# Attention scores: three bf16 parts turned by DMA, or f32 transposes on TensorE with matmuls on 32-row tiles

## The chip, the core and the metric

The kernel runs on one core of one Trainium2 chip. The time is the device time of one execution in microseconds (us). The kernel before ran three times; its median is 323.96 us.

## What is computed

x has 2 batches of 1,024 tokens with 256 channels, all float32. The layer-normed x goes into an attention and into a spline network, and both are added to x:

```python
x = L0_attn_x
xn = _layernorm(x, axis=-1)
x = x + _L0_attn_ref(xn, ...) + _L0_ffn_ref(xn, ...)

# attention: H = 16 query heads, G = 4 key/value heads, D = 16 channels a head
q = _apply_rope(_rmsnorm((x @ Wq.T).reshape(b, t, H, D), q_norm_w), cos, sin)
k = _apply_rope(_rmsnorm((x @ Wk.T).reshape(b, t, G, D), k_norm_w), cos, sin)
v = (x @ Wv.T).reshape(b, t, G, D)
att = einsum('bhqd,bhkd->bhqk', q, k) / sqrt(D)       # each k head serves 4 q heads
att = where(causal, att, -inf)
att = softmax(50.0 * tanh(att / 50.0))
y = einsum('bhqk,bhkd->bhqd', att, v)  ...  @ Wo.T + bo
```

The spline network normalises once more, picks one of 64 tiles for each token from the signs of its channels, needs the least and greatest value of each tile's four channels over all tokens, and adds a piecewise linear function to four channels of each token.

## The kernel before

The 2,048 tokens are 16 query tiles (`NT`) of 128, eight a batch. A **unit** is one query tile against one key tile, for all 16 heads: `UNITS` lists 72 of them, for each query tile first the diagonal one, then the key tiles to its left (tile 0 has unit 0, tile 1 units 1 and 2, tile 2 units 3 to 5, tile 3 units 6 to 9, tile 4 begins with unit 10). A full unit is 2,048 columns on 128 partitions; a diagonal unit is packed into 1,536, since half of its upper half is masked.

For each unit TensorE (PE) writes the scores into PSUM (`score`), ScalarE (ACT) computes Tanh of them into `probs` in SBUF and then Exp in place, and PE multiplies with the values (`value`, three units later, `LAG`). The scores take four banks of PSUM, and there is one copy: scores of unit u+1 are written once the Tanh of unit u has ended. Values accumulate in `oacc` (two banks). The last two banks, `banks`, are a ring that all the small products share in turn (`USES`, `take`).

Everything else is a **task**: `PLAN` is a table written out by hand that says behind which unit each task runs, and in which order, and each engine walks through the same table and does its share of each task. Unit -1 is the phase before the first unit. The tasks that matter here: `norm_a`, `norm_b` (statistics, POOL's 1/std, normalising), `turn` (transpose of the normalised tile), `project` (queries, keys and values), `rope_a` (sums of squares on VectorE (DVE), cosine and in some groups sine products and RMS on POOL), `rope_b` (times 1/RMS). ACT does its Exp of unit u-1 behind the Tanh of unit u; for units in `EAGER` it does the Exp right behind its own Tanh.

Scores need f32 accuracy. Before, rotated queries and keys are split into three bf16 parts (`rope_split`, `rope_c`, lines 1036 to 1055, tile `parts`), and the parts are laid out (`rope_d`, line 1010, on ACT line 633 for tile 0) in `combos`, eight slots of 16 channels for each head: the slots of a query head hold parts 1, 2 and 3 so that one bf16 matmul over 128 rows sums all the products of parts that matter. Tiles 0 to 2 are then transposed by PE (`cross`, line 822) and copied out by ACT and DVE; tiles 3 to 15 are transposed by DMA from SP's queue (lines 411 and 414) into `qT` and `kT`. `score` for a full unit is four bf16 matmuls over 128 rows and 512 columns (line 718). A diagonal unit first writes the causal mask (line 726, four matmuls), and then for each key head one matmul of 256 columns and two half-width ones of 128 (lines 730, 733).

## Time and profile before

| | |
|---|---|
| median of 3 runs | 323.96 us (320.84 to 328.59) |
| the profiled execution's own time | 323.21 us |
| its span | 321.2 us |
| ACT busy | 255.7 us (80%) |
| PE busy (matmuls) | 263.0 us (82%) |
| DVE busy | 201.4 us (63%) |
| POOL busy | 165.9 us (52%) |
| mean granted clock of PE | 0.963 |
| chain that ended last, by engine | ACT 37%, PE 32%, issue 15%, DVE 9%, DMA 5% |
| DMA packets | 38,942, of them 35,506 under 512 B |

The span runs from the first to the last instruction; the own time adds what lies around it. Busy times of an engine are those in which at least one of its instructions is under way; matmuls overlap, so a busy PE is not one at its peak. A wait is the idle time before an instruction, with the instruction that ended it behind the arrow.

### The profile page before, as it was taken

Reading aid. Unit: us, or ns where it says so; the run is one execution under the profiler, and the core shown is the slowest. Engines: PE = TensorE matmul, PEld = TensorE weight load, DVE = VectorE, ACT = ScalarE, POOL = GpSimd, SP = SyncE. Lnnn points to the kernel's source line nnn. Section 1 sums busy time; section 2 is a strip of 40 time slices with the busy share of each in tenths; the row PEclk is TensorE's granted clock in tenths of the full one; section 3 lists DMA queues with packets and bytes.
Section 4 is the critical chain, followed back from the end, with each engine's and each line's share of the span. In section 5 each row is a group of like instructions: output and inputs, shape, how many; then the busy total and the mean of one; then the engine's idle time right before and its main releaser. Section 6 shows DMA issues by size and latency. Waiting matters only on the chain.

```text
span 321.2 us, 9466 instructions
## 1 busy us (share of the span) xinstructions
PE 263.0 (82%) x3925; PEld 167.7 (52%) x3966; DVE 201.4 (63%) x507; ACT 255.7 (80%) x164; POOL 165.9 (52%) x276
## 2 busy tenths in 40 slices
PE   7594778689789897799978998999897788887775
PEld 6272454346555564455645655666554455554453
DVE  2699687484835979568599477777624364805424
ACT  2331476479899999997999787977989999999970
POOL 5648205869892454562788859374302330055550
PEclk9987799969999999999999999999999999979998
DMA  7400013306200540443516400015200000000222
GB/s 255 157 4 3 1 22 18 70 15 122 43 2 0 85 87 6 88 89 67 92 18 88 88 2 2 2 37 90 48 2 3 2 2 2 2 2 3 108 80 78
DMA packets 38942, 15.13 MB, mean 47 GB/s; under 512 B 35506, under 2 KB 37620, under 8 KB 38900
## 3 DMA queue, kind: packets, MB, share of 16 engines
q1 hardware_dynamic: 37664, 13.51, 20.4%
q10 hardware_dynamic: 1236, 1.01, 1.0%
q8 instruction: 32, 0.52, 0.7%
q14 instruction: 10, 0.08, 0.1%
HBM read 3.24 MB, written 2.10 MB: 17 GB/s over the span
## 4 chain that ended last, share of the span: by engine, by line
ACT 37%; PE 32%; issue 15%; DVE 9%; DMA 5%; ACTq 1%; POOL 0%; DVEq 0%; POOLq 0%
ACT probs L663 22%; ACT probs L673 15%; PE oacc L757 6%; PE scores L718 4%; PE scores L726 4%; PE scores L730 4%; PE scores L733 4%; DMA xs<-x 2%; DMA qT<-combos 2%; PE bank L858 2%; PE bank L794 2%; DVE combos L1010 1%; PE bank L805 1%; PE bank L822 1%; PE bank L844 1%
## 5 line engine op out<-in xcount | busy, mean ns | idle before, releaser
L673 ACT ACTIVATE probs<-scores 128x2048 f32<-128x2048 f32 (+1 forms) x72 | 128.6, 1786 | 33.4 <-PE scores L733 22.1
L663 ACT ACTIVATE probs<-probs 128x2048 f32<-128x2048 f32 (+1 forms) x72 | 130.5, 1820 | 0.1
L718 PE MATMUL scores<-qT,kT 128*128 128x512 bf16 x183 | 50.2, 387 | 27.7 <-ACT probs L673 25.5
L757 PE MATMUL oacc<-probs,val 128*32 128x128 f32 x1792 | 62.1, 280 | 2.0 <-ACT probs L663 2.0
L757 PEld LDWEIGHTS oacc<-probs,val 128*32 128x32 f32 x1792 | 46.6, 111 | 22.5 <-issue 16.0
L718 PEld LDWEIGHTS scores<-qT,kT 128*128 128x128 bf16 x224 | 18.7, 99 | 47.5 <-ACT probs L673 31.8
L494 POOL TENSOR_TENSOR sq<-raw 128x640 f32<-128x640 f32 x6 | 8.0, 1333 | 40.7 <-DVE raw L1100 32.0
L1010 DVE COPY combos<-parts 128x768 bf16<-128x768 bf16 (+1 forms) x94 | 25.5, 332 | 0.0
L605 POOL TENSOR_TENSOR big<-chosen,delta 128x256 f32<-128x256 bf16 x16 | 9.3, 612 | 27.6 <-DVE delta L1267 27.6
L726 PE MATMUL scores<-causal_bf,idb 128*128 128x384 bf16 x64 | 13.8, 339 | 10.4 <-ACT probs L673 5.1
L580 POOL TENSOR_TENSOR big<-xn,chosen 128x1024 f32<-128x1024 f32 x4 | 8.2, 2038 | 22.4 <-DVE ysl L1201 12.5
L1152 DVE COPY oT<-oacc 128x512 f32<-128x512 f32 x16 | 11.0, 686 | 13.5 <-PE oacc L757 11.4
L504 POOL TENSOR_TENSOR rot<-raw,tab 128x512 f32<-128x512 f32 (+1 forms) x16 | 15.3, 978 | 6.9 <-ACT val L652 6.9
L730 PE MATMUL scores<-qT,kT 128*128 128x256 bf16 x64 | 18.9, 295 | 0.0
L858 PE MATMUL bank<-wo_sb,yT 128*128 128x256 f32 x64 | 18.1, 405 | 0.8 <-DVE yT L1169 0.6
L1163 DVE TENSOR_TENSOR osum<-bank,suffix 128x272 f32<-128x272 f32 x16 | 7.0, 440 | 18.1 <-PE bank L844 17.8
L573 POOL TENSOR_SCALAR xn<-xn,again 128x256 f32<-128x256 f32 x16 | 16.4, 1038 | 0.4
L1175 DVE TENSOR_TENSOR xs<-xs,bank 128x256 f32<-128x256 f32 x16 | 6.7, 419 | 15.5 <-PE bank L858 7.8
L733 PE MATMUL scores<-qT,kT 128*64 128x128 bf16 x128 | 16.4, 253 | 0.0
L1169 DVE COPY yT<-bank 128x256 f32<-128x256 f32 x16 | 6.7, 420 | 14.1 <-PE bank L850 14.1
L593 POOL TENSOR_TENSOR cand<-chosen,ends 128x256 f32<-128x256 bf16 x8 | 4.7, 613 | 20.5 <-DVE low L1221 14.9
L726 PEld LDWEIGHTS scores<-causal_bf,idb 128*128 128x128 bf16 x64 | 5.5, 98 | 16.7 <-issue 9.7
(176 smaller groups left out, 501.8 us busy)
## 6 DMA issues: line engine op xcount, KB each, us to landing
xs<-x SPq DMA_DIRECT2D x3, 512.0 KB, 7.5
out<-xs SPq DMA_DIRECT2D x3, 512.0 KB, 2.7
val_low<-val SPq DMA_DIRECT2D x16, 32.0 KB, 1.8
out<-xs SPq DMA_DIRECT2D x4, 128.0 KB, 2.0
wproj_sb<-wproj SPq DMA_DIRECT2D x1, 384.0 KB, 4.1
xs<-x SPq DMA_DIRECT2D x1, 256.0 KB, 3.4
xs<-x ACTq DMA_DIRECT2D x1, 256.0 KB, 7.7
wo_sb<-wo ACTq DMA_DIRECT2D x1, 256.0 KB, 7.0
```

The costliest lines, as they stand in the source:

```text
L504: last = POOL.tensor_tensor(rv[:, :, h0:h1], heads[:, :, h0:h1], cos, ALU.mult)
L573: ins = POOL.tensor_scalar(xn[:, t], xn[:, t], again[:, t:t + 1], None, ALU.mult)
L663: nc.scalar.activation(pr, pr, ACT.Exp, scale=SOFT_CAP).then_inc(exp_done, 1)
L673: nc.scalar.activation(used(probs[:, u % PRING], u), used(scores[:], u), ACT.Tanh, scale=SCORE_SCALE)\
L718: last = nc.tensor.matmul(scores[:, R * g:R * g + R, :], kT[:, kt, g, :], qT[:, s % QRING, R * g:R * g + R, :], start=True, stop=True)
L726: nc.tensor.matmul(bank[:, g, 0:PACK], idb[:], causal_bf[:], start=True, stop=False, skip_group_check=True)
L730: nc.tensor.matmul(hi[:, g], kT[:, kt, g, :], q[:, :, HALF:P], start=False, stop=False, skip_group_check=True)
L733: last = nc.tensor.matmul(lo[HALF * k:HALF * k + HALF, g], kT[:, kt, g, 0:HALF], q[:, R // 2 * k:R // 2 * k + R // 2, 0:HALF], start=False ...
L757: last = nc.tensor.matmul(acc, val[:, kt, g, :], probs[:, u % PRING, R * g + r, :], start=False, stop=(u == LAST[s]), skip_group_check=True)
L858: last = nc.tensor.matmul(bank[:, 0:C], yT[:, c], wo_sb[:, c], start=(c == 0), stop=(c == 1))
L1010: last = V.tensor_copy(c[:, h0:h1, places], v.broadcast_to([P, h1 - h0, count, D]))
L1152: V.tensor_copy(oT[:, s % ORING], oacc[:, s % 2]).then_inc(oacc_read, 1)
```

## The change

Queries and keys stay f32. `rope_b` now writes its product, times 1/RMS, into a padded tile `spread` [128, 2, 5, 4, 32]: four queries' blocks and one keys' block, in each of which the four key heads have 32 columns, 16 of them in use and 16 zero (written once by POOL). PE transposes those blocks in f32 (`cross` with four transposes, `cross_k` with one a tile), so that key head g lies on rows 32g to 32g+15. `score` then multiplies with f32 matmuls on row tiles: the four key heads on four different 32-row strips, each into its own bank. In a diagonal unit all four groups' 256-column matmuls stand together, and then the eight half-width ones, and the wait for queries and keys stands behind the causal matmuls. `rope_split`, `rope_c`, `rope_d`, the tiles `parts` and `combos`, and the DMA transposes are gone; the transposes' results are copied out of the shared banks by DVE (tile 0's queries by ACT; keys of tiles 0 and 1 go through `oacc`). `PLAN` is a new table with `rstd` as a task of its own, `EAGER` has 22 units for 8, and the first phase is another: tiles 2 and 3 of x are loaded third on SP's queue, the three large loads of x wait for them, and the six small loads that ACT's queue issued behind them are now on SP's; the sine products of the first group stand behind the RMS (`rope_n`).

```diff
@@ tiles
-        parts = sb("parts", [P, 3, 2, QKW], bf16)
-        combos = sb("combos", [P, 2, HG, SLOTS, D], bf16)
-        qT = sb("qT", [P, QRING, H, P], bf16)
-        kT = sb("kT", [P, NT, G, P], bf16)
+        spread = sb("spread", [P, 2, R + 1, G, ROW])
+        qT = sb("qT", [P, NT, R, P])
+        kT = sb("kT", [P, NT, P])
@@ SP's queue
             sp.dma_start(wproj_sb[:], wproj).then_inc(wproj_in, 16)
+            sp.dma_start(xs[:, 2:4], x[:, 2:4]).then_inc(x_in[1], 16)
+            sp.wait_ge(x_in[1], 16)
...
-                sp.wait_ge(combos_ready, t + 1)
...
-                    sp.dma_start_transpose(qT[:, t % QRING], combos[:, t % 2, 0:H].rearrange("p h s d -> p (h s d)"))\
-                        .then_inc(turned, 16)
-                    sp.wait_ge(turned, moved(t) - 16)
-                sp.dma_start_transpose(kT[:, t], combos[:, t % 2, H:HG].rearrange("p h s d -> p (h s d)"))\
-                    .then_inc(turned, 16)
@@ POOL, head_rms
+                if k == 1:
+                    pool.wait_ge(rot_ready, 1)
@@ PE, score
+                def crossed_in():
+
+                    if u == FIRST[s]:
+                        after(("cross", s))
+                        if s < HELD:
+                            pe.wait_ge(k_ready, s + 1)
+                        else:
+                            after(next(task for task in CROSS_K if task[1] <= s < task[1] + task[2]))
...
-                        last = nc.tensor.matmul(scores[:, R * g:R * g + R, :], kT[:, kt, g, :],
-                                                qT[:, s % QRING, R * g:R * g + R, :], start=True, stop=True)
+                        last = nc.tensor.matmul(scores[:, R * g:R * g + R, :], kT[rows_of(g), kt], qT[rows_of(g), s],
+                                                start=True, stop=True)
...
+                    crossed_in()
                     for g in range(G):
-                        q = qT[:, s % QRING, R * g:R * g + R]
-                        nc.tensor.matmul(hi[:, g], kT[:, kt, g, :], q[:, :, HALF:P], start=False, stop=False,
-                                         skip_group_check=True)
-                        for k in range(2):
-                            last = nc.tensor.matmul(lo[HALF * k:HALF * k + HALF, g], kT[:, kt, g, 0:HALF],
-                                                    q[:, R // 2 * k:R // 2 * k + R // 2, 0:HALF], start=False, stop=True,
-                                                    skip_group_check=True)
+                        nc.tensor.matmul(hi[:, g], kT[rows_of(g), kt], qT[rows_of(g), s, :, HALF:P],
+                                         start=False, stop=False, skip_group_check=True)
+                    for k in range(2):
+                        for g in range(G):
+                            last = nc.tensor.matmul(lo[HALF * k:HALF * k + HALF, g], kT[rows_of(g), kt, 0:HALF],
+                                                    qT[rows_of(g), s, R // 2 * k:R // 2 * k + R // 2, 0:HALF],
+                                                    start=False, stop=True, skip_group_check=True)
@@ PE, tasks
+                elif kind == "cross_k":
...
+                    held = oacc[:, 1, P * t0:P * t0 + P] if t0 < HELD else take(task)
+                    pe.wait_ge(rot_ready, t0 + n)
+                    for i in range(n):
+                        last = nc.tensor.transpose(held[:, P * i:P * i + P], spread[:, (t0 + i) % 2, R].rearrange("p g d -> p (g d)"), idn[:])
...
                 elif kind == "cross":
                     t = task[1]
+                    bank = take(task)
+                    pe.wait_ge(rot_ready, t + 1)
+                    for r in range(R):
+                        last = nc.tensor.transpose(bank[:, P * r:P * r + P], spread[:, t % 2, r].rearrange("p g d -> p (g d)"), idn[:])
+                    last.then_inc(filled, 1)
@@ DVE, rope_b
-                link(V.tensor_tensor(rall, rall, inv.rearrange("p (h o) -> p h o", o=1).broadcast_to([P, m, D]), ALU.mult))
+                    V.tensor_tensor(spread[:, t % 2, 0:R, :, 0:D].rearrange("p r g d -> p g r d"),
+                                    rall[:, HG * i:HG * i + H].rearrange("p (g r) d -> p g r d", g=G),
+                                    ib[:, HG * i:HG * i + H].rearrange("p (g r) d -> p g r d", g=G), ALU.mult)
+                    V.tensor_tensor(spread[:, t % 2, R, :, 0:D], rall[:, HG * i + H:HG * i + HG],
+                                    ib[:, HG * i + H:HG * i + HG], ALU.mult).then_inc(rot_ready, 1)
@@ constants
-REWARM = 20
+REWARM = 8
-EAGER = (3, 4, 9, 39, 43, 44, 45, 46)
+EAGER = (0, 1, 3, 4, 5, 6, 7, 8, 9, 29, 37, 38, 39, 41, 42, 43, 44, 45, 46, 68, 69, 70)
```

What the table does is seen in the order of instructions. On PE, from the matmuls that keep it warm at the end of the first phase to the scores of unit 0 (in each row the line, the tile written, the tiles read, and partitions x columns), before:

```order
L775 MATMUL bank<-masked 128x128 x20
L822 MATMUL oacc<-idb,combos 128x128 x16
L822 MATMUL bank<-idb,combos 128x128 x4
L726 MATMUL scores<-causal_bf,idb 128x384 x4
L730 MATMUL scores<-qT,kT 128x256
L733 MATMUL scores<-qT,kT 64x128 x2
L730 MATMUL scores<-qT,kT 128x256
L733 MATMUL scores<-qT,kT 64x128 x2
L730 MATMUL scores<-qT,kT 128x256
L733 MATMUL scores<-qT,kT 64x128 x2
L730 MATMUL scores<-qT,kT 128x256
L733 MATMUL scores<-qT,kT 64x128 x2
```

and with the change:

```order
L760 MATMUL bank<-masked 128x128 x8
L802 MATMUL oacc<-idn,spread 128x128
L809 MATMUL bank<-idn,spread 128x128 x4
L712 MATMUL scores<-causal_bf,idb 128x384 x4
L716 MATMUL scores<-qT,kT 128x256 x4
L720 MATMUL scores<-qT,kT 64x128 x8
```

Twenty transposes have become five, and the score matmuls of the four groups stand together by width.

On DVE, behind the `rope_b` products of the first tiles in the first phase, before (the end of tile 1's `rope_b`, then the split and layout of tile 0):

```order
L1028 TENSOR_TENSOR rot<-rot,ssq 128x320
L1036 CAST parts<-rot 128x320
L1038 TENSOR_TENSOR rot<-rot,parts 128x320
L988 TENSOR_REDUCE ssq<-sq 128x40
L1054 CAST parts<-rot 128x320
L1055 TENSOR_TENSOR parts<-rot,parts 128x320
L1010 COPY combos<-parts 128x16x48
L1010 COPY combos<-parts 128x4x3x16
L1010 COPY combos<-parts 128x16x32
L1010 COPY combos<-parts 128x4x2x16
```

and with the change (tile 0's `rope_b`, its keys' copy, then the sums of squares of tiles 2 and 3):

```order
L1000 TENSOR_TENSOR rot<-rot,tmp 128x320
L1005 RECIPROCAL ssq<-rms 128x20
L1014 TENSOR_TENSOR spread<-rot,ssq 128x4x4x16
L1017 TENSOR_TENSOR spread<-rot,ssq 128x4x16
L1087 COPY kT<-oacc 128x128
L967 TENSOR_REDUCE ssq<-sq 128x40
```

Nothing stands any more between the rotated tile and its transposes, and tile 1's `rope_b` has moved behind the sums of tiles 2 and 3.

## Rows read from the trace of the kernel before

**Rows 1.** Timeline of ACT, steady stretch: start us, us, engine, line, operation, tiles.

```profile
266.47 1.89 ACT L673 ACTIVATE probs<-scores 128x2048 f32<-128x2048 f32 x1
...
270.03 1.89 ACT L673 ACTIVATE probs<-scores 128x2048 f32<-128x2048 f32 x1
```

**Rows 2.** Timeline of ACT, Tanhs of units 0, 1, 2, 6 and 10.

```profile
33.55 1.45 ACT L673 ACTIVATE probs<-scores 128x1536 f32<-128x1536 f32 x1 [3.93 <-PE scores L733]
...
39.12 1.45 ACT L673 ACTIVATE probs<-scores 128x1536 f32<-128x1536 f32 x1 [2.42 <-PE scores L733]
...
41.84 1.87 ACT L673 ACTIVATE probs<-scores 128x2048 f32<-128x2048 f32 x1
...
65.41 1.45 ACT L673 ACTIVATE probs<-scores 128x1536 f32<-128x1536 f32 x1 [5.78 <-PE scores L733]
...
81.43 1.44 ACT L673 ACTIVATE probs<-scores 128x1536 f32<-128x1536 f32 x1
```

**Rows 3.** Waits of ACT: total us, times, longest.

```profile
ACT probs L673 <- PE scores L733: 22.1, 15, 5.8
ACT probs L673 <- PE scores L718: 11.2, 10, 2.6
```

**Rows 4.** Timeline of the opening, all engines.

```profile
11.48 0.22 ACT L652 COPY val<-scores 128x64 f32<-128x64 f32 x1
...
12.06 1.81 DVE L969 TENSOR_SCALAR xn<-xs,mv,rstd 128x256 f32<-128x256 f32 x2 [1.18 <-POOL rstd L486]
...
14.68 0.59 ACT L641 COPY xnT<-bank 128x512 f32<-128x512 f32 x1 [2.99 <-PE bank L788]
14.73 0.80 DVE L988 TENSOR_REDUCE ssq<-sq 128x40 f32<-128x640 f32 x1
...
18.57 0.49 DVE L1021 TENSOR_TENSOR rot<-rot,tmp 128x320 f32<-128x320 f32 x1
...
20.63 2.02 POOL L504 TENSOR_TENSOR rot<-raw,tab 128x512 f32<-128x512 f32 x2 [6.91 <-ACT val L652]
21.05 1.28 DVE L1036 CAST parts<-rot 128x320 bf16<-128x320 f32 x1
...
32.42 0.33 POOL L522 TENSOR_SCALAR rms<-rms 128x40 f32<-128x40 f32 x1
```

**Rows 5.** Timelines of PE, and of ACT for the last row.

```profile
48.57 0.81 PE L805 MATMUL bank<-wproj_sb,xnT 128*128 128x384 f32 x2
49.22 0.81 PE L794 MATMUL bank<-wproj_sb,xnT 128*128 128x384 f32 x2
...
96.29 0.81 PE L726 MATMUL scores<-causal_bf,idb 128*128 128x384 bf16 x4 [0.54 <-ACT probs L673]
...
261.71 1.04 PE L718 MATMUL scores<-qT,kT 128*128 128x512 bf16 x4 [0.78 <-ACT probs L673]
262.68 1.08 PE L757 MATMUL oacc<-probs,val 128*32 128x128 f32 x32
...
98.61 1.45 ACT L673 ACTIVATE probs<-scores 128x1536 f32<-128x1536 f32 x1 [0.66 <-PE scores L733]
```

**Rows 6.** Timeline of PE, value matmuls on the upper and lower row half.

```profile
47.24 0.25 PE L768 MATMUL oacc<-probs,val 64*32 64x64 f32 x2
47.26 0.25 PE L768 MATMUL oacc<-probs,val_low 64*32 64x64 f32 x2
```

**Rows 7.** Chain of waits before unit 6: start us, us, what.

```profile
54.07 5.64 DMA qT<-combos
```

**Rows 8.** Costliest groups: busy, mean ns, idle before.

```profile
L1010 DVE COPY combos<-parts 128x768 bf16<-128x768 bf16 (+1 forms) x94 | 25.5, 332 | 0.0
```

**Rows 9.** Timeline of PE behind the last Exp.

```profile
311.50 1.63 PE L757 MATMUL oacc<-probs,val 128*32 128x128 f32 x32 [0.72 <-ACT probs L663]
313.06 0.69 PE L850 MATMUL bank<-idn,y 128*128 128x128 f32 x2
```

**Rows 10.** By stretch: busy us of PE, PEld, DVE, ACT, POOL; PE clock.

```profile
66.00:120.00 54.00, 47.62 (x746) 29.30 (x750) 35.49 (x97) 50.89 (x30) 36.00 (x57) 0.97 0.29 52
```

More of the change, by code:

```diff
@@ L174 @@
-    62: [("grid_c",), ("pick", 3), ("out_project", 12), ("drain", 14), ("pick_add", 3)],
-    66: [("pick", 0)],
-    67: [("pick_add", 0), ("out_norm", 13)],
+    -1: [("norm_a", 0, 2), ("rstd", 0, 2), ("tables",), ("norm_b", 0, 2), ("turn", 0, 1), ("turn", 1, 1),
+        ("norm_a", 2, 2), ("project", 0), ("rstd", 2, 2), ("project", 1), ("norm_b", 2, 2), ("turn", 2, 2),
+        ("rope_a", 0, 2), ("project", 2), ("causal",), ("rope_n", 0, 2), ("rope_b", 0, 1), ("project", 3),
+        ("cross_k", 0, 1), ("cross", 0), ("rope_a", 2, 2)],
@@ new lines @@
+    7: [("rope_b", 4, 2), ("cross_k", 4, 2), ("norm_b", 8, 4), ("drain", 2), ("sums", 0)],
+    8: [("turn", 8, 2), ("rope_a", 6, 2)],
+    9: [("cross", 4), ("suffix", 0, 0), ("norm_a", 12, 4)],
+    10: [("cross", 5)],
+    11: [("out_norm", 0), ("suffix", 0, 1)],
+    12: [("rope_b", 6, 2), ("base_a", 0), ("out_turn", 0), ("out_norm", 1)],
+    13: [("rstd", 12, 4), ("cross_k", 6, 2), ("out_project", 0)],
+    14: [("out_turn", 1), ("out_norm", 2)],
+    15: [("cross", 6), ("out_project", 1)],
@@ new lines @@
+    26: [("norm_b", 12, 4), ("out_turn", 3), ("cross", 9), ("turn", 12, 2)],
+    27: [("project_a", 12), ("base_a", 3), ("rope_b", 10, 2), ("project", 12), ("out_norm", 4)],
+    28: [("out_project", 3), ("drain", 5), ("cross_k", 10, 2)],
+    29: [("base_b", 3), ("cross", 10), ("project_a", 13), ("project", 13), ("turn", 14, 2), ("drain", 6),
+        ("rope_a", 12, 2)],
+    30: [("out_turn", 4), ("project_a", 14), ("project", 14)],
+    31: [("out_project", 4), ("out_norm", 5)],
+    32: [("out_turn", 5), ("cross", 11), ("rope_b", 12, 2)],
@@ L188 @@
            "extremes", "grid_a", "pick")
-USES = [t for t in TASKS if t[0] in IN_PSUM and not (t[0] == "project" and t[1] < EARLY)]
+USES = [t for t in TASKS if t[0] in IN_PSUM and not (t[0] == "project" and t[1] < EARLY)
+        and not (t[0] == "cross_k" and t[1] < HELD)]
 STATS = [t for t in TASKS if t[0] == "norm_a"]
@@ L370, in projected, with unrotated, group, rows_of @@
                 engine.wait_ge(read, use(("project", t)) + 1)
-        def moved(t):
-            return 16 + 32 * (t - CROSSED + 1)
+        def unrotated(engine, rope):
+            engine.wait_ge(rot_ready, rope[1] + rope[2])
+        def group(t0):
+            k = next(k for k, (_, a, n) in enumerate(ROPES) if a <= t0 < a + n)
+            return k, t0 - ROPES[k][1]
+        def rows_of(g):
+            return slice(ROW * g, ROW * g + D)
         def packed(t):
```

373 lines of the change are left out of this document (141 added, 232 removed).

## The prediction

> **What bounds the kernel now.** I read the parts of the page first (busy time by engine, the chain of waits), then the timeline of ScalarE, then its waits, then the opening on every engine, then TensorE around three kinds of block. The reader is to see three things.
>
> First, the loop is ScalarE's. A unit (one query tile against one key tile) is one Tanh and one Exp over 2,048 columns, and between two Tanhs with no wait lie 270.03 - 266.47 = 3.56 us [rows 1]. A diagonal unit has 1,536 columns: 41.84 - 39.12 = 2.72 us [rows 2] (Tanh 1.35, Exp 1.37). The loop has 56 of the one and 16 of the other: 56 x 3.56 + 16 x 2.72 = 243 us that no step of this change touches.
>
> Second, the rest is not evenly spread. The first Tanh starts at 33.55, unit 6 (the diagonal of query tile 3) at 65.41 after a wait of 5.78, unit 10 (tile 4) at 81.43 [rows 2]. ScalarE waits for scores 22.1 + 11.2 us, more than a third of it before unit 6 [rows 2, 3]. From unit 10 to the end of the last Exp, 311.50 [rows 9], are 230 us, of which 12 x 2.72 + 50 x 3.56 = 211 are work and 19 waits and restarts.
>
> Third, PE has a cover of one Exp, 1.8 us: the scores PSUM has one copy, so the next unit's scores are computed between the end of a Tanh and the end of the Exp behind it. A full unit takes 1.04 us [rows 5] and hides. A diagonal one runs from 96.29 until the Tanh at 98.61, 2.3 us, and sticks out by 0.66 [rows 5]; nine Tanhs after unit 10 show 0.56 to 0.77 of this kind, one of them stands there.
>
> **The change, part by part.** The sum is made against the profiled execution (span 321.2, its own time 323.2, so 2.0 lie around the span; the median of the runs shown is 324.0, 0.2% above it).
>
> *First Tanh.* Before, squares of tiles 0 and 1 were read at 11.70 but their reduction started at 14.73, behind norm_b of tiles 2 and 3 (12.06, 1.81 us) and the sine products [rows 4]. Tiles 2 and 3 of x now come third on SP's queue with the large loads held back behind them, and rstd and norm_b come ahead of the projection's end, so I let the reduction start at 11.8 (bounds: 14.7, if x lands no earlier; 11.7, when the squares are there). Reduction and Newton steps: 18.57 - 14.73 = 3.8; the sine products, moved behind them, 1.0 (they lay between 13.8 and 14.7); rope_b of a tile (21.05 - 18.57)/2 = 1.24 [rows 4], plus 0.3 because its product is now two. That gives 18.1. Then five f32 transposes: an f32 record of 384 columns takes (49.22 - 48.57)/2 = 0.325 us [rows 5], 0.85 ns a column, so 128 columns 0.11 and five with their latency 0.9. ScalarE's copy of 512 columns 0.59 [rows 4]; the causal matmuls run beside it, since the wait for the queries now stands behind them. Then 1.1 us of score matmuls (below). First Tanh at **21** (24, if x is not earlier; 22 to 23, if PE is at the lower clock). Gone is what lay between 21.05 and 33.55 [rows 4, 2]: splitting into three bf16 parts, laying them out, 20 transposes, three copies.
>
> *Units 1 to 3.* Tile 1: rope_b, five transposes and two copies end near 23, the Tanh of unit 0 at 22.4, so unit 1 starts at 24.0, unit 2 behind the Exp at 26.8. Unit 3 needs tile 2, whose RMS is POOL's: 20.63 to 32.75, 12.1 us before [rows 4]. POOL now starts it when rope_b of tile 0 is done, 18.1, and ends at 30.2. Then rope_b of two tiles (2.3, since the keys of both cross together), norm_b 1.4 to 1.8, two copies 1.1, the scores 1.1: unit 3 at **36**. So the stall that goes at the start partly comes back here: ScalarE waits some 7 us. This is what is late next.
>
> *Units 3 to 10.* Unit 6 waited for SP's queue: combos written, then a queries' transpose of 5.64 us and the keys' [rows 7]. That goes, with its 27 DMA transposes, and SP's queue keeps only the val_low moves. Tile 3 is rotated by 33 and copied by 42. Unit 4 starts two Exps and a Tanh after unit 3 (40.5), unit 6 at 47.6, unit 10 at 47.6 + 2.72 + 3 x 3.56 = **61.0**. Tile 4 must be there: project 5 ends near 38, POOL takes 12.1 and sq 1.3, rope_b, transposes and copies 4: 56, so it is, with 5 us to spare. Unit 10 comes 20.4 us earlier.
>
> *Score matmuls, full unit.* Before, four bf16 matmuls of 512 columns over all 128 rows; now four f32 ones in four different 32-row strips. No such operation is in the trace. Bounds: if nothing overlaps, 4 x 512 columns x 2 records x 0.85 ns = 3.5 us; if the four strips run together, 2 x 0.43 = 0.87. The nearest rows are the value matmuls: 32 f32 records of 128 columns would take 3.5 us in a row and start to end in 1.08 [rows 5], four column strips at once; and matmuls on rows 0 to 63 and 64 to 127 start 0.02 us apart, faster than one of them could stream [rows 6]. I take 1.0 with latency: as before, and hidden under the Exp. The Trainium skill (TensorE: Matmul & The Clock Gate, Part 3) gives 3.07 times, not 4, for four row strips of 512 columns; by it the block would be an estimated 1.15 us, still hidden.
>
> *Score matmuls, diagonal.* The causal part keeps its 0.65. Before, full-width and half-width matmuls alternated by group; now four of 256 columns go together (0.43) and then eight of 128 (0.22): 0.65 + 0.65 + 0.3 for latency and changes of shape = 1.6, under 1.8. The nine waits of 0.66 go, and as much of two longer ones: -7.2. Not below that, as the rest of these waits is not the scores' own.
>
> *EAGER.* The table grows from 8 to 22 units. ScalarE's work stays, but at each end of an eager stretch a Tanh follows a Tanh with no Exp between and the score block lies open, 1.2 us. After unit 10 there were three ends, now five: +2.4.
>
> *PE's new work.* 16 x 5 transposes, 9 us over the loop; the copies out of the two shared banks put 23 more turns into a ring that was passed by 20 others. PE has room (busy 47.6 of 54 us in a full stretch, [rows 10], much of it the overlap of weight loads and drains), and I put one late block down at +1.0 in all.
>
> *VectorE, POOL, DMA.* VectorE loses 25.5 us of laying [rows 8] and about as much of casts and subtractions, and gets 14 us of copies: costs nothing, it isn't what ScalarE waits for; the cover is ScalarE's own work. The memset of spread falls into POOL's idle time before 5.4.
>
> *The end.* From 311.50 to 321.2, 9.7 us; out_turn 14 (0.69, [rows 9]) now stands ahead of the last value block: 9.0.
>
> *Sum:* 61.0 + 230.1 - 7.2 + 2.4 + 1.0 = 287.3 for the last Exp, + 9.0 = 296.3, + 2.0 = **298**.
>
> **The rivals.**
>
> *Half kept.* The same mechanism with the high ends: first Tanh at 24, POOL's chain 15 instead of 12 (+3 at unit 3), 0.5 us for each of 12 transposed tiles that PE fits in late (+6). 298 + 12 = 310. For it: PE was busy 47.6 of 54 us after 66 [rows 10]; my chain has no slack at unit 3. Against: VectorE is freed.
>
> *Strips in order (slower).* The two passes of an f32 matmul use the same strip. If TensorE starts matmuls strictly in program order and each f32 matmul's passes stand together, pass two of group 0 holds up group 1: 5 x 0.43 = 2.15 us a block instead of 0.87. Place: the scores of all 72 units; it decides once the block is over 1.8. Each full unit waits 0.5 more, 28 us; a diagonal block gets 0.65 + 5 x 0.21 + about 0.9, 2.7, so 16 x 0.9 = 14 more. 298 + 28 + 14 = 340, more where PE is the bound besides, to 360. The Trainium skill states this order (same page and part: matmuls are strict in start and end). Against: the value matmuls are f32 too, and 32 records in 1.08 us can't be reached if the passes of each strip hold up the next (17 x 0.11 = 1.9) [rows 5].
>
> *Strips do not overlap, the change does not do what it says (slower).* 3.5 us a block: 56 x (3.5 + 1.0) + 16 x (4 + 1.2) of PE plus some 90 of other work, 425 us. Against: rows 5 and 6. For: the rows share only columns or halves, never four row strips into four banks.
>
> *A cold clock (slower).* If strips of 16 live rows hold PE at 1.2 GHz, every block doubles: scores 1.9, values 2.0, and PE bounds the loop at some 340 or more. Against: value matmuls with 32 live columns kept it at 0.97 of 2.4 GHz between 66 and 120 [rows 10].
>
> **How the numbers follow.** Forecast 0.60 (own range 289 to 305), half kept 0.22 (305 to 317), strips in order 0.08, no overlap 0.04, cold clock 0.04, and 0.02 for a mix that ends near no change. The range 288 to 314 takes in the first and most of the second; it leaves out the slower cases and the last piece. A difference under 2% can't be told from none here (the three runs before span 320.8 to 328.6). Faster by over 2% (under 317.5): 0.81; within 2%: 0.05; slower: 0.14.
>
> **What would show it.** First Tanh near 21 and unit 3 near 36 with its wait on the scores whose releaser is POOL's RMS; unit 6 near 48 without a wait; unit 10 near 61; score records of four strips starting within 0.1 us and a full block of about 1 us; diagonal Tanhs after unit 10 without their 0.66; no DMA transposes; VectorE near 165 us busy. Wrong would be: score blocks over 1.8 us; a granted clock under 0.9 in the loop; unit 10 after 68; more than 20 us of waits after unit 10.

## The result and the profile after

The changed kernel takes 312.12 us (median of four runs, 309.81 to 314.46) against 323.05 for the kernel before (four runs, 320.84 to 328.59). The ratio is 0.966, interval 0.956 to 0.976. (Ratios here and below leave out, as slow, every execution more than 1.5% above the fastest of its kernel; medians and ranges hold all.) I had forecast 298: the sign is right and the time lies inside the range, but the gain is 11 us where I had worked out 26.

From the page of the profiled execution (312.28 us, span 310.1, mean granted clock 0.96): busy times, granted clock by slice, DMA packets, and the chain that ended last by engine:

```profile
span 310.1 us, 10136 instructions
PE 272.2 (88%) x4382; PEld 166.7 (54%) x4382; DVE 173.9 (56%) x413; ACT 256.1 (83%) x161; POOL 160.6 (52%) x279
PEclk9998699999999999999999999999999989999677
DMA packets 4287, 6.50 MB, mean 21 GB/s; under 512 B 850, under 2 KB 2964, under 8 KB 4244
PE 51%; ACT 33%; DVE 6%; issue 4%; POOL 4%; DMA 1%; ACTq 0%; DVEq 0%; POOLq 0%
```

ScalarE is as busy as before (256.1 to 255.7), DMA packets fell from 38,942 to 4,287, VectorE lost 27.5 us. PE is what grew: 88% busy, and first in the chain. The clock row is the one to remember: the `86` of the fourth and fifth slices, the 8 of the 33rd and the `677` at the end are stretches in which the granted clock is at the lower of its two levels, 1.2 GHz instead of 2.4, for a part of the slice.

The Tanhs that answer to [rows 2], from the timeline of ScalarE (start us, us, engine, line, operation, tiles, and the idle time ahead with what ended it): units 0, 3, 4, 5, 6, 10 and 15, and then the last unit with its Exp.

```profile
22.14 1.45 ACT L661 ACTIVATE probs<-scores 128x1536 f32<-128x1536 f32 x1 [1.28 <-PE scores L720]
...
37.61 1.45 ACT L661 ACTIVATE probs<-scores 128x1536 f32<-128x1536 f32 x1 [6.91 <-PE scores L720]
...
43.08 1.88 ACT L661 ACTIVATE probs<-scores 128x2048 f32<-128x2048 f32 x1 [0.85 <-PE scores L706]
...
48.43 1.88 ACT L661 ACTIVATE probs<-scores 128x2048 f32<-128x2048 f32 x1 [1.53 <-PE scores L706]
...
52.40 1.45 ACT L661 ACTIVATE probs<-scores 128x1536 f32<-128x1536 f32 x1 [0.15 <-PE scores L720]
...
66.83 1.45 ACT L661 ACTIVATE probs<-scores 128x1536 f32<-128x1536 f32 x1 [0.15 <-PE scores L720]
...
84.24 1.45 ACT L661 ACTIVATE probs<-scores 128x1536 f32<-128x1536 f32 x1 [0.30 <-PE scores L720]
...
294.12 1.88 ACT L661 ACTIVATE probs<-scores 128x2048 f32<-128x2048 f32 x1 [0.94 <-PE scores L706]
296.03 1.91 ACT L650 ACTIVATE probs<-probs 128x2048 f32<-128x2048 f32 x1
```

Laid beside my sum:

| us from the span's start | before | forecast | after |
|---|---|---|---|
| first Tanh | 33.55 | 21 | 22.14 |
| unit 3 | 46.77 | 36 | 37.61 |
| unit 6 | 65.41 | 47.6 | 52.40 |
| unit 10 | 81.43 | 61.0 | 66.83 |
| end of the last Exp | 311.45 | 287.3 | 297.94 |
| last Exp to the end | 9.8 | 9.0 | 12.2 |

The span is 13.8 us longer than forecast: 5.8 arise before unit 10, 4.8 between it and the last Exp, 3.2 behind it.

**Before unit 10.** PE between the score blocks of units 3, 4 and 5 (timeline of PE):

```profile
38.59 0.91 PE L779 MATMUL bank<-wproj_sb,xnT 128*128 128x384 f32 x2
...
41.28 0.60 PE L773 MATMUL bank<-idn,xn 128*128 128x128 f32 x4
41.81 1.14 PE L706 MATMUL scores<-qT,kT 16*128 16x512 f32 x8
...
46.32 0.91 PE L779 MATMUL bank<-wproj_sb,xnT 128*128 128x384 f32 x2 [0.28 <-DVE raw L1057]
47.16 1.14 PE L706 MATMUL scores<-qT,kT 16*128 16x512 f32 x8
```

A full unit's block of four strips takes 1.14 us, eight records, as wished. But the block of unit 4 starts only at 41.81, behind four projection halves (38.59 to 41.3) and the turn of tiles 6 and 7, although unit 3's Tanh ended at 39.06. I had laid out these units by ScalarE's work alone.

**The diagonal block** (timeline of PE, unit 15), which answers to the causal row of [rows 5]:

```profile
82.20 0.82 PE L712 MATMUL scores<-causal_bf,idb 128*128 128x384 bf16 x4 [0.24 <-ACT probs L661]
82.96 0.71 PE L716 MATMUL scores<-qT,kT 16*128 16x256 f32 x8
83.60 0.47 PE L720 MATMUL scores<-qT,kT 16*64 16x128 f32 x16
```

Its start to the Tanh at 84.24 is 2.04 us, where I had 1.6 and before showed 2.3. The wait of such a Tanh fell from 0.66 to 0.30, and did not vanish.

**The end**, PE's timeline and then busy time by stretch (PE, PEld, DVE, ACT, POOL; the third number from the end is the granted clock):

```profile
291.91 2.09 PE L706 MATMUL scores<-qT,kT 16*128 16x512 f32 x8
293.92 1.94 PE L742 MATMUL oacc<-probs,val 128*32 128x128 f32 x32
295.79 2.08 PE L845 MATMUL bank<-wo_sb,yT 128*128 128x256 f32 x4
297.80 2.43 PE L742 MATMUL oacc<-probs,val 128*32 128x128 f32 x64
```

```profile
220.00:270.00 50.00, 42.05 (x792) 25.18 (x792) 23.57 (x61) 47.74 (x29) 9.05 (x13) 0.97 0.01 2
...
270.00:300.00 30.00, 26.09 (x412) 16.27 (x400) 12.18 (x26) 26.90 (x16) 17.70 (x19) 0.83 0.11 42
...
288.50:298.70 10.20, 10.20 (x112) 6.50 (x112) 2.35 (x7) 8.43 (x5) 4.63 (x5) 0.50 0.14 53
```

From 288.5 to 298.7, and again from 305.6, the clock is at 1.2 GHz; a shorter fall, 247.5 to 250.9, stands earlier in the loop. A score block takes 2.09 us for 1.14 and a value block 1.94 for 1.08: PE arrives at the last Exp with the value blocks of two units still to do (x64). PE had been busy 84% of the stretch from 220 to 270. The last idle time ahead of the fall is 0.98 us, before the score block at 287.58. Longer ones (1.20 us before the block at 121.39, 1.41 before that at 245.64) stand in the loop too, the first of them with no fall near it.

### The profile page after: what moved, and what is told of

The parts are those of the page before. It is cut to its first block, busy times and chain, and to the rows that moved or that the text cites. A ratio compares the mean times of both kernels' runs of the same rounds, so it can differ in the third digit from the quotient of the medians.

```text
span 310.1 us, 10136 instructions
## 1 busy us (share of the span) xinstructions
PE 272.2 (88%) x4382; PEld 166.7 (54%) x4382; DVE 173.9 (56%) x413; ACT 256.1 (83%) x161; POOL 160.6 (52%) x279
## 2 busy tenths in 40 slices
DMA packets 4287, 6.50 MB, mean 21 GB/s; under 512 B 850, under 2 KB 2964, under 8 KB 4244
## 4 chain that ended last, share of the span: by engine, by line
PE 51%; ACT 33%; DVE 6%; issue 4%; POOL 4%; DMA 1%; ACTq 0%; DVEq 0%; POOLq 0%
ACT probs L661 22%; ACT probs L650 11%; PE scores L706 11%; PE oacc L742 9%; PE bank L845 5%; PE scores L712 3%; PE bank L779 3%; PE scores L716 3%; PE scores L720 2%; PE bank L831 2%; PE oacc L745 2%; PE oacc L753 1%; PE bank L790 1%; PE bank L852 1%; DMA xs<-x 1%
## 5 line engine op out<-in xcount | busy, mean ns | idle before, releaser
L706 PE MATMUL scores<-qT,kT 16*128 16x512 f32 x448 | 65.1, 651 | 16.4 <-ACT probs L661 16.3
L742 PEld LDWEIGHTS oacc<-probs,val 128*32 128x32 f32 x1792 | 47.1, 112 | 36.2 <-issue 28.8
L706 PEld LDWEIGHTS scores<-qT,kT 16*128 16x128 f32 x448 | 17.9, 187 | 29.7 <-ACT probs L661 24.9
L845 PE MATMUL bank<-wo_sb,yT 128*128 128x256 f32 x64 | 20.5, 449 | 0.6 <-DVE yT L1124 0.6
L510 POOL TENSOR_TENSOR rot<-raw,tab 128x512 f32<-128x512 f32 (+3 forms) x18 | 14.0, 801 | 5.1 <-DVE spread L1017 3.8
L579 POOL TENSOR_SCALAR xn<-xn,again 128x256 f32<-128x256 f32 x16 | 15.1, 958 | 0.4
L1091 DVE COPY qT<-bank 128x512 f32<-128x512 f32 x15 | 10.3, 690 | 8.1 <-PE bank L809 7.9
L845 PEld LDWEIGHTS bank<-wo_sb,yT 128*128 128x128 f32 x64 | 12.3, 213 | 4.5 <-issue 2.1
L1122 DVE TENSOR_TENSOR y<-osum,oinv 128x256 f32<-128x256 f32 x16 | 14.0, 874 | 0.6
L745 PEld LDWEIGHTS oacc<-probs,val 128*32 128x32 f32 x512 | 7.9, 109 | 10.4 <-issue 8.1
L599 POOL TENSOR_TENSOR cand<-chosen,ends 128x256 f32<-128x256 bf16 x8 | 4.7, 613 | 13.8 <-DVE low L1176 7.4
```

The lines of the kernel that those rows point to most:

```text
L510: last = POOL.tensor_tensor(rv[:, i, h0:h1], heads[:, i, h0:h1], cos, ALU.mult)
L579: ins = POOL.tensor_scalar(xn[:, t], xn[:, t], again[:, t:t + 1], None, ALU.mult)
L706: last = nc.tensor.matmul(scores[:, R * g:R * g + R, :], kT[rows_of(g), kt], qT[rows_of(g), s], start=True, stop=True)
L742: last = nc.tensor.matmul(acc, val[:, kt, g, :], probs[:, u % PRING, R * g + r, :], start=False, stop=(u == LAST[s]), skip_group_check=True)
L745: nc.tensor.matmul(acc[:, HALF:P], val[:, kt, g, :], hi[:, g, r], start=(g == 0), stop=(u == LAST[s]), skip_group_check=True)
L845: last = nc.tensor.matmul(bank[:, 0:C], yT[:, c], wo_sb[:, c], start=(c == 0), stop=(c == 1))
```

## The experiments

**The theories.** A: the block runs on four strips at once, and the missing time is PE's order of tasks before unit 10 plus the many small ends of eager stretches. B: PE's total work has become the bound. C: the clock falls because of what the score matmuls are, f32 on 16 live rows, not because PE idles. Each run is compared with the kernel before on the same chip. The x runs were made on one chip, the y and z runs on another and the w runs on a third, so a small difference between these groups says little. `y1_change_again` is the change itself, run again as a measure for y and z.

### One strip for all heads

All four key heads read the rows of head 0. The scores are then those of one key head only; all else is the same.

```diff
-                    return slice(ROW * g, ROW * g + D)
+                    return slice(0, D)
```

> The changed kernel, but all four key heads' score matmuls read rows 0 to 15, so they share one 32-row strip; the scores of key heads 1 to 3 are therefore not theirs, the instructions are as many and as large. Theory A (the four strips run side by side, which is why a block of eight f32 records of 512 columns took 1.14 us): side by side is gone, a full block takes 8 x 0.43 = 3.4 us, and with 1.0 us of values PE bounds the loop; 56 x 4.6 + 16 x 5 + other work of PE, 400 us or more. Theory B (the strips matter little, an f32 matmul of 16 rows is cheap for another reason): within 10 us of 312.

Measured: 721.47 us (before 325.25), span 719.2, mean clock 0.604. PE's timeline, at the upper and at the lower level, and a stretch of the loop:

```profile
62.11 3.69 PE L706 MATMUL scores<-qT,kT 16*128 16x512 f32 x8
...
312.33 7.19 PE L706 MATMUL scores<-qT,kT 16*128 16x512 f32 x8
```

```profile
300.00:420.00 120.00, 119.86 (x727) 67.27 (x730) 28.43 (x64) 39.35 (x24) 34.48 (x71) 0.59 0.01 2
```

On one strip the block takes 3.69 us, eight records 0.43 apart: overlapping four strips is worth 3.69 / 1.14 = 3.2 times. The Trainium skill (TensorE: Matmul & The Clock Gate, Part 3) gives 3.07 times, and my side estimate by it, 1.15 us, is what the row shows. The total, however, was far above what A had expected. The last row says why: PE is busy 119.86 of 120 us, and the granted clock is 0.59. For most of the stretch it stands at 1.2 GHz with next to no idle time, and a block takes 7.19 us. (The Trainium skill, TensorE: Matmul & The Clock Gate, Part 1, has activity release the throttle; here busy time alone doesn't, and the row decides.) What PE did before the clock fell fits too: between 180 and 220 us it fell four times, near 183.5, 190.5, 200.5 and 217.5, each time inside a score block that had begun at the upper level (179.66, 187.64, 196.80, 214.14). This run turned the question from A to C. It changes two things at once, though: 16 live rows, and one strip for all heads.

### More work for PE

```diff
-                    for r in range(R):
+                    for r in [*range(R), *range(R)] if t >= 2 else range(R):
```

> The changed kernel with the four f32 query transposes of tiles 2 to 15 done twice (14 x 4 x 0.11 = 6.3 us more of PE, nothing else). Theory A (ScalarE bounds the loop; PE is late only at some units, where its tasks stand between two score blocks): one or two of the 14 places are late, +1 to +2.5 us. Theory B (PE is now the bound, which is where the forecast gain went): all of it shows, +5 to +6.5 us.

309.57 us (309.32 to 318.69), ratio 0.954 (0.945 to 0.963). B's 5 to 6.5 us are not reached: 14 tiles' transposes done twice, some 6 us of PE, cost about 3 us when spans at the same clock are compared (307.1 to 307.4 at 0.97 to 0.98, against 304.0 and 304.6 below, on another chip), a little more than A had. In the longest execution, the profiled one, the clock was at the lower level from 264 to 299.

### Extra matmuls towards the end

Behind the tasks of units 56 to 71, two dummy matmuls over all 128 rows into a bank of the ring.

```diff
+                if 56 <= u < 72:
+                    n = len([t for t in USES if any(t in PLAN.get(v, ()) for v in range(-1, u + 1))])
+                    pe.wait_ge(read, n - 1)
+                    for _ in range(2):
+                        nc.tensor.matmul(banks[n % 2][:, 0:P], masked[:], masked[:], start=True, stop=True)
```

> The changed kernel with two dummy f32 matmuls of 128 columns (0.44 us) behind PE's tasks of each of the units 56 to 71, into the free one of the two shared banks. Theory A (PE's clock was at half between 247.5 and 250.9 and between 288.5 and 298.7 of the span because PE had idled 0.6 to 1.4 us a unit; this cost the wait of 1.5 before unit 60, that of 1.1 before unit 71 and some 2.4 in the tail): the clock stays up until the last Exp, 3 to 5 us less. Theory B (the clock does not depend on this idle time, or the dummies make PE late): no gain, 0 to +3 us.

308.70 us (308.49 to 309.33), ratio 0.952 (0.945 to 0.959), clock 0.981, at the upper level from 35.5 until 302.2. The last Exp ends at 296.65 and 9.9 us are left. The fall near the end did not come, as A had it. That the kernel is faster with useless work in it is not shown: the interval overlaps that of the change (0.956 to 0.976) and of its repetition below. The dummies take their own toll: 0.99 us of wait before unit 57 where 0.30 stood, 0.65 before unit 63 where none stood.

### Every unit eager

```diff
-EAGER = (0, 1, 3, 4, 5, 6, 7, 8, 9, 29, 37, 38, 39, 41, 42, 43, 44, 45, 46, 68, 69, 70)
+EAGER = tuple(range(72))
```

> The changed kernel with EAGER for all 72 units: each Exp right behind its own Tanh, no Tanh behind a Tanh. Theory A (an Exp behind its own Tanh starts 0.13 to 0.15 us later than behind another; a Tanh behind a Tanh lays the score block open, 1.4 to 2.1 us): 50 more eager units cost 50 x 0.14 = +7, the five open blocks (1.4, 1.4, 2.0, 2.1 and the one before unit 3, which stays) give back about 6; the waits of diagonal units stay: between -1 and +2 us. Theory B (the 0.14 is noise): -6 us.

317.81 us (310.22 to 326.07), ratio 0.962 (0.948 to 0.977), profiled span 308.0. The four open blocks after unit 10 (Tanh behind Tanh: waits of 1.32, 1.33, 1.86 and 1.99 us in the change) are gone. But full units now take 3.71 us from Tanh to Tanh where 3.56 stood, so the 0.14 is real; and waits for PE grew, to 1.48 us before unit 39 (0.25 in the change) and 1.03 before unit 43 (0.43). From unit 10 to unit 54, ahead of any fall of the clock in either loop, this run takes 165.1 us and the change 162.7. So making every unit eager gains nothing.

### The change again, and its parts

> The changed kernel as it is, for comparison on the same chip as the next three: 309 to 315 us, 0.966 of the kernel before; its spread comes from when PE's clock falls near the end.

310.06 us (306.34 to 318.26), ratio 0.959 (0.951 to 0.966). The profiled execution has the upper level from 36.5 to 302.7, and a span of 304.0. A stretch of it, then the Tanh of unit 60 in it and in the profile of the change above:

```profile
270.00:304.00 34.00, 24.94 (x428) 15.61 (x428) 15.70 (x34) 25.17 (x15) 16.23 (x16) 0.98 0.17 64
```

```profile
250.42 1.87 ACT L661 ACTIVATE probs<-scores 128x2048 f32<-128x2048 f32 x1
...
252.02 1.88 ACT L661 ACTIVATE probs<-scores 128x2048 f32<-128x2048 f32 x1 [1.44 <-PE scores L706]
```

The Tanhs of units 3 to 59 start within 0.07 us of each other in the two profiles. They part by 1.5 us at unit 60, behind the first one's short fall (247.5 to 250.9), and by 1.0 more at unit 71, in its long one. Here the last Exp ends at 295.27, and 8.7 us are left. The same kernel thus shows what the clock costs it: 310.1 - 304.0 = 6.1 us between two executions. Idle time does not tell them apart: the 0.98 us ahead of the long fall stand in this profile too, before the score block at 285.96, and no fall follows. Its other executions, too, follow the clock: span 304.6 at 0.981, 307.8 at 0.960, 313.5 at 0.928, 316.0 at 0.923.

Old order of the loads (tiles 2 and 3 of x, with the six small loads, back on ACT's queue, and no wait of SP):

> The changed kernel with the old order of loads: x of tiles 2 and 3 on ACT's queue behind three others, the six small loads behind it, and the large loads of x with nothing held back. Theory A (the early landing of x of tiles 2 and 3 is what let the first sums of squares start at 12.2 and not behind norm_b): x lands near 9.8, norm_b of tiles 2 and 3 ends near 13, and the first Tanh, unit 3 and the end come 1 to 3 us later. Theory B (the opening is bound by something else, or the gain is lost at unit 3): within 0.5 us.

310.43 us, ratio 0.963 (0.957 to 0.969). As A had it, x's tiles 2 and 3 are read at 9.84 (7.79 in the profile of the change), the first reduction runs at 13.09 (12.21), and unit 3 comes at 39.47 for 37.58. The medians can't tell it from the change, because executions of y1 lost time to the clock; by the profiled ones the new loads are worth 1.9 us at unit 3, some of which may be the clock's (lower level until 44 here, until 36.5 in y1). At equal clocks the spans differ by less: 305.5 for 304.6 at 0.981.

RMS of the tiles 2 and 3 on VectorE instead of POOL:

> The changed kernel with the RMS of tiles 2 and 3 (14 small operations, 5.4 us on POOL) done by VectorE behind the queries' copy of tile 1. Theory A (the wait of 7.0 us before unit 3 is POOL's chain for tiles 2 and 3, and VectorE is idle for 4.4 of it): RMS ready near 28.5 instead of 30.7, unit 3 some 2 us earlier, and the end too, 1.5 to 2.5. Theory B (behind it something else is due at once, so the gain is taken back before unit 10): less than 0.5.

306.76 us, ratio 0.954 (0.947 to 0.960). The RMS is ready at 27.87 for 30.27 in y1, yet unit 3 starts at 37.39 for 37.58. Two things stand between. On VectorE the statistics of four further tiles come first (27.91 to 29.7). And PE had the lower level from 20.5 to 41.0, so the score block of unit 3 took 3.4 us (33.97 to the Tanh at 37.39) where 2.0 is its length at the upper one. At high clocks a gain of about 1 us is left: spans of 303.0 to 303.6 at 0.982 to 0.987, where y1 has 304.6 at 0.981.

PE's tasks of tiles 6 and 7 moved to later units:

```diff
-    3: [("drain", 0), ("project_a", 4), ("project", 4), ("project_a", 5), ("project", 5), ("turn", 6, 2)],
-    4: [("project_a", 6), ("rope_a", 4, 2), ("project", 6), ("cross", 3), ("splines",), ("norm_a", 8, 4),
-        ("slopes",), ("drain", 1), ("project_a", 7)],
-    6: [("rstd", 8, 4), ("project", 7)],
+    3: [("drain", 0), ("project_a", 4), ("project", 4), ("project_a", 5), ("project", 5)],
+    4: [("cross", 3), ("turn", 6, 2), ("rope_a", 4, 2), ("splines",), ("norm_a", 8, 4),
+        ("slopes",), ("drain", 1)],
+    5: [("project_a", 6), ("project", 6)],
+    6: [("rstd", 8, 4), ("project_a", 7), ("project", 7)],
```

> The changed kernel with PE's tasks around units 3 to 6 in another order: turn of tiles 6 and 7 and the projections of tiles 6 and 7 each one or two units later, cross of tile 3 first in unit 4. Theory A (the waits of 0.95 before unit 4 and 1.64 before unit 5 are PE's own work of 3.2 us and more between two score blocks, which I had not laid out): unit 4's wait falls by 0.5 to 0.6 and unit 5's by 1 or more, the end 1 to 2 us earlier. Theory B (the tasks are late again one unit on, since the sum of PE's work there is more than ScalarE's): less than 0.5.

320.2 us (310.48 to 321.38), no gain. At the place A spoke of it was right: waits before units 4 and 5 are 0.41 and none, and unit 6 is at 50.78 for 52.37. Then the clock falls twice (57.3 to 67.5, 84.6 to 94.8), and unit 14 waits 5.85 us. Ahead of its scores PE transposes the keys of tiles 6 and 7, and ahead of them it idles 4.3 us: it waits last for a copy on VectorE (line 1125, at 84.87) that stands behind the products of those two tiles, and these stand beside long ones on POOL (timeline, both engines; the last two rows are the second tile's):

```profile
77.18 5.05 POOL L565 TENSOR_TENSOR xs<-xs,xn 128x1024 f32<-128x1024 f32 x2
...
79.93 2.38 DVE L1018 TENSOR_TENSOR spread<-rot,ssq 128x64 f32<-128x64 f32 x1
...
82.31 2.55 POOL L569 TENSOR_TENSOR xs<-xs,vec 128x1024 f32<-128x1024 f32 x1
82.57 2.37 DVE L1018 TENSOR_TENSOR spread<-rot,ssq 128x64 f32<-128x64 f32 x1
```

Both times the short product ends 0.08 us behind POOL's long one (82.31 behind 82.23, 84.94 behind 84.86). The second fall of the clock follows right on that idle time of PE (81.1 to 85.3). Five of the six executions took 319.0 to 321.4 us at mean clocks of 0.928 to 0.945, the sixth 310.48 at 0.954; what the move itself gives or costs can't be read from them.

### Live rows

The strips now take all 32 of their rows, 16 of which are zeros: the same sums, the same number of matmuls and columns.

```diff
-                    return slice(ROW * g, ROW * g + D)
+                    return slice(ROW * g, ROW * g + ROW)
```

> The changed kernel with all 32 rows of each strip in the score matmuls, instead of the 16 that hold a head; the other 16 are zeros that the padded transposes write anyway, so the sums are the same. Theory A (PE's clock falls in the loop because a matmul with 16 live rows in a strip counts for little as activity: with all heads on one strip PE was never idle and still ran at 0.60): more live rows keep the clock up, granted clock 0.98 against 0.96, no fall after unit 10 before the last Exp, 3 to 6 us less than the changed kernel's median and a narrower spread. Theory B (the rows named don't count, or only non-zero data does, or the falls come from idle time alone): same clock, same time within 1 us.

306.27 us (305.86 to 306.63), ratio 0.952 (0.948 to 0.957). Costliest groups and a stretch:

```profile
L706 PE MATMUL scores<-qT,kT 32*128 32x512 f32 x448 | 63.9, 640 | 17.2 <-ACT probs L661 17.1
```

```profile
270.00:300.00 30.00, 23.84 (x424) 14.93 (x424) 15.03 (x33) 25.25 (x15) 16.30 (x16) 1.00 0.18 68
```

This is the test of C. A record's time doesn't change (640 to 651 ns), PE is even less busy here (23.84 for 26.09 of 30 us), and the clock reads 1.00 where it was 0.83. All executions are at 0.976 to 0.986, within 0.8 us of each other, where y1's were 12 us apart; of y1's four at a clock of 0.96 or more (306.34 to 310.13 us), three are longer than the longest here. Only the live rows differ. Over all runs the picture is the same: with 16 rows on four strips, and the regrouped diagonal, seven of nine profiled executions fell to the lower level between unit 10 and the last Exp, each for 3 to 34 us in all; with 32 rows none of five did. Rows are not all there is to the clock: the kernel before, with 128 rows, showed 0.947 to 0.979 beside these runs, and its profile has such a fall too (281 to 285).

With it, the RMS on VectorE and one dummy matmul behind units 58 to 71:

> 32 rows, the RMS of tiles 2 and 3 on VectorE, and one dummy matmul (0.22 us) behind PE's tasks of units 58 to 71. Theory A: the three add up, 303 to 305 us. Theory B (rows don't count): as the next one.

305.97 us, ratio 0.951 (0.946 to 0.955), short of A's 303 to 305: no gain over the 32 rows alone is shown. The same with 16 rows:

> As the kernel before this one, with 16 rows. Theory A: 305 to 308 us, the part of the clock's falls before unit 58 stays. Theory B: equal to the kernel with 32 rows.

308.73 us (306.29 to 311.94), ratio 0.958 (0.953 to 0.964). Its clocks are 0.940 to 0.976, its twin's 0.971 to 0.986, and its profiled execution fell to the lower level between 259.2 and 279.7, which its twin's did not: the rows are what holds the clock, and one dummy a unit is no substitute.

### The diagonal block by key head again

The half-width matmuls go back into the loop over the key heads, as the kernel before had them; strips and f32 stay.

> The changed kernel with the old order in a diagonal unit: for each key head its 256-column matmul and then its two half-width ones. Theory A (standing together by width is what shortened the diagonal block from 2.3 to 2.0 us, by fewer changes of shape and by strips side by side): the block gets 1 us longer or more, each of the 12 diagonal Tanhs after unit 9 waits 1 more, +10 to +14 us. Theory B (PE reorders across strips by itself, the order hardly matters): below +2 us.

415.62 us, ratio 1.289 (1.280 to 1.298). Two of its key heads in PE's timeline:

```profile
213.55 0.69 PE L716 MATMUL scores<-qT,kT 16*128 16x256 f32 x2
214.17 0.43 PE L719 MATMUL scores<-qT,kT 16*64 16x128 f32 x4
```

A key head now takes 0.99 us (213.55 to 214.54, where the next starts), and four at that pace 4.0, against 1.04 for all four when they stand together by width. The diagonal Tanhs wait up to 8.8 us and the mean clock is 0.779. I had expected 10 to 14 us and got 105 between the medians; with the clock moving along, these runs don't split the two. What they show is that the regrouping by width is not tidiness: it is what makes the f32 block fit.

### A better version

All three on top of the 32 rows, each holding the one before: the first half of tile 7's projection moved from unit 4 to unit 5; unit 2 added to `EAGER`; the RMS of tiles 2 and 3 on VectorE.

> 32 rows in each strip, and the first half of tile 7's projection one unit later (behind unit 5's scores instead of ahead of them). Theory A (the wait of 1.64 before unit 5 is PE's work between the score blocks of units 4 and 5): that wait falls by about 1.1, unit 6, unit 10 and the end come 1 us earlier. Theory B (it is given back behind it): the end within 0.3 us.

> As the one before, and EAGER also for unit 2, so that its Exp runs in the wait of 7 us before unit 3. Theory A (units 3 to 5 are PE's, so ScalarE's 1.8 us less show only in part): unit 4 waits 1.8 more for its scores, no gain there, below 0.5 us in all. Theory B (ScalarE's work is what counts there, as in my forecast): 1.8 us earlier.

> As the one before, and the RMS of tiles 2 and 3 on VectorE. Theory A: unit 3 near 36 instead of 37.6, and all that follows as much earlier; 302.5 to 304.5 us, below both kernels. Theory B (what follows is bound by another chain): same as the one before within 0.5.

| | median | ratio | unit 3 | unit 6 | unit 10 | last Exp ends | span |
|---|---|---|---|---|---|---|---|
| 32 rows (z1) | 306.27 | 0.952 | 37.65 | 52.44 | 66.87 | 295.35 | 304.1 |
| + w1 | 306.30 | 0.953 | 36.88 | 50.48 | 65.09 | 294.76 | 303.5 |
| + w2 | 306.53 | 0.955 | 36.97 | 50.57 | 65.19 | 294.89 | 303.7 |
| + w3 | 304.85 | 0.949 | 36.15 | 49.75 | 64.38 | 294.11 | 302.9 |

Moving one projection half took the wait before unit 5 from 1.53 to 0.34 and gains 1.2 us between units 3 and 6. (The other 0.8 by which w1 leads at unit 6 was there at unit 3, where the two kernels don't differ yet.) 1.04 of it is given back in a new wait before unit 14, and the median shows no gain, as B had it. Unit 2 eager frees 1.8 us of ScalarE ahead of unit 4, and that wait grows from 0.85 to 2.50: PE's order decides there, not ScalarE's. The RMS is ready 2.7 us earlier (27.20 for 29.93), but statistics of four further tiles stand behind it on VectorE until 28.97, and unit 3 comes only 0.8 earlier, with 4.30 us of wait left:

```profile
36.15 1.45 ACT L662 ACTIVATE probs<-scores 128x1536 f32<-128x1536 f32 x1 [4.30 <-PE scores L721]
```

The last one is the best here: 304.85 us (304.51 to 307.15), interval 0.944 to 0.955, faster than the kernel before by 5% and 7 us under the change as measured. Its interval lies below that of the first measurement of the change (0.956 to 0.976) and overlaps that of the repetition (0.951 to 0.966).

## Why the prediction was right in sign and wrong in size

The mechanism came about: four strips at once, no splitting, no DMA transposes, an earlier start. The gain fell short by more than half, by two steps above all. The sum put the granted clock at nothing, and its fall cost the profiled execution 6.1 us. And units 3 to 10 were laid out by ScalarE alone, where PE was late for 2.5 us. Three smaller ones follow: restarts behind eager units, the diagonal block, and the opening.

**First Tanh** (forecast 21, measured 22.14). The sum over x's earlier arrival was sound: the reduction ran at 12.21 (I had 11.8), and at 13.09 with the old loads. From there to the sine products I had 3.8 us and it took 4.7. Three of VectorE's small operations took 0.35 to 0.59 us where the same ones had taken 0.2.

**Unit 3** (36; 37.61). The named wait came, 6.91 us for my 7, and behind POOL's RMS. The opening of VectorE shows the hand-over:

```profile
30.39 0.33 POOL L528 TENSOR_SCALAR rms<-rms 128x40 f32<-128x40 f32 x1
...
30.82 0.28 DVE L1005 RECIPROCAL ssq<-rms 128x20 f32<-128x20 f32 x1 [4.41 <-POOL rms L528]
```

POOL's chain ended at 30.72, 0.5 us later than forecast. What stands behind it took 6.9 us for my 5.8, and there the granted clock was at its lower level, from 29 to 36: the causal part alone took 1.11 us (35.27 to 36.38) for 0.76.

**Units 3 to 10** failed. "Unit 4 starts two Exps and a Tanh after unit 3, unit 6 at 47.6" laid out ScalarE alone, in a stretch where PE had projections, turns and value blocks between two score blocks. The waits for PE before units 4, 5 and 6 are 0.85 + 1.53 + 0.15 = 2.5 us, of the 3.2 that arose up to unit 6. w1 and y4 moved those tasks and the waits shrank; w2 freed ScalarE and nothing was gained. The rest of the 3.2, and the 1.0 more to unit 10, stand where ScalarE hardly waits (0.15 before unit 10): units 3 to 9 are eager, and such a unit takes 3.71 us (59.17 to 62.88) for my 3.56.

**Full score block** (1.0; 1.14, hidden) was right in mechanism, and *strips do not overlap* is refuted: on one strip it is 3.69. *Strips in order* falls too. In the block at 86.47 the first four records start within 0.03 us of each other, and the four of the second pass follow together 0.5 us later, so the passes of one strip don't hold up the next.

**Diagonal block** (1.6; 2.04, over the cover of 1.8) failed in size. The causal part takes 0.76 for 0.65, the 256-column matmuls 0.64, the half-width ones 0.40, and 0.24 pass before the Tanh. The waits of diagonal Tanhs behind unit 10 fell from 8.3 to 4.2 us, so they gave back 4.1 instead of 7.2.

**EAGER** came out by luck in one half and stood in no term in the other. Open blocks behind unit 10 cost 1.13 + 1.13 + 1.88 us before and 1.32 + 1.33 + 1.86 + 1.99 in y1: 2.4 more, as forecast, but by four blocks of 1.3 to 2.0 us, where I had five of 1.2 (behind unit 70 only the last unit follows, without a wait). The other half: an Exp right behind its own Tanh starts later than one that has another unit's to work on, 1.48 us after a diagonal Tanh's start (22.14 to 23.62) where before it was 1.35 (39.12 to 40.47). Behind unit 10 there are 13 eager units for 5 before, so 8 x 0.14 = 1.1 us. From unit 10 to the last Exp y1 needs 228.5 us for my 226.3. The diagonal and the restarts are 3.1 + 1.1; the other waits of full units fell by 2.1, and the late block that I had put down at 1.0 did not come; 1.1 I haven't assigned.

**The clock** was the wrong step that mattered most. I gave *a cold clock* 0.04 and argued from value matmuls with 32 live columns that had run at 0.97 [rows 10]. Those have 128 live rows, the new score matmuls 16. The rival was true in mechanism, at a fraction of its price: not the whole loop, but stretches of it (in the profiles 3 to 34 us), 6 us in the profiled execution (2.6 in the loop, 3.4 in the tail), and a wide scatter. Its rows are x1 (busy throughout at 0.59), y1 (the same kernel without the falls) and z1 (32 rows, 1.00).

**VectorE** (165; 173.9 us) lost what was forecast in laying out and splitting, but some of its operations became longer, those that stand beside POOL's among them: the product into `y` took 874 ns on average for 511. **The end** (9.0; 12.2, and 8.7 in y1) was right but for the clock; `out_turn` 14 ahead of the last value block is gained only where PE isn't late.

Summed up: of 13.8 us, 6.1 are the clock's fall behind unit 10. 5.8 arose before unit 10, of which 2.5 are waits for PE's own order, 1.6 the opening up to unit 3 and the rest mostly restarts of eager units. 2.2 arose between unit 10 and the last Exp. Without the clock's falls the end was 0.3 us shorter than forecast.

**Open.** Why the clock falls at just these places, in one execution and not in another, and also, a little, in the kernel before. How far idle time has a part in it: in y4 a fall follows 4.3 us of it, in x1 there was next to none. Whether 32 live rows on a single strip would have kept x1 at the upper level; no run separates the rows from the strip there. Whether POOL really is what stretches VectorE's products (0.22 us to 2.38): they end together, but no run moved the one away from the other. How the 105 us of the diagonal order divide between block and clock.

## What to carry to other kernels

When matmuls are made smaller in rows, read the granted clock, not only the block's length: the busy share says nothing of it, and filling a strip's unused rows with zeros cost no time here. In a stretch where the bound engine waits, lay out the engine it waits for, instruction by instruction; its own work gives only the lower bound. Put matmuls of one tile shape together before the next shape begins.

## What was not expected of the hardware

- f32 matmuls on four 32-row strips, 512 columns: 1.14 us together, 3.69 on one strip. 16 or 32 live rows cost the same (651 and 640 ns a record, on average).
- PE busy 119.86 of 120 us at a granted clock of 0.59, with 16-row matmuls on one strip; 23.84 of 30 us busy at 1.00 with four strips of 32 rows.
- Alternating between 128-column and 64-column tiles for each key head: 0.99 us a key head, where all four take 1.04 when they stand by width.
- A VectorE product of 128 x 64 elements took 2.38 us beside a POOL product of 128 x 1,024, where 0.22 is its usual time, and ended 0.08 us behind it.
